# Decoder layer: heads projected before the mixing, and a new order of the early and middle work

**Profiler page.** How to read it: one execution, slowest core, us unless ns; L and a number is a source line. 1 busy time by engine, 2 the same in 40 slices (tenths; PEclk the granted TensorE clock), 3 DMA queues, 4 the chain that set the end, 5 groups by cost and what they waited for, 6 DMA issues and landing times.

```text
span 60.7 us, 1033 instructions; the slowest of 8 cores (58.8 to 60.7 us)
## 1 busy us (share of the span) xinstructions
PE 49.0 (81%) x364; PEld 32.0 (53%) x364; DVE 26.4 (44%) x124; ACT 17.7 (29%) x39; POOL 20.7 (34%) x36
## 2 busy tenths in 40 slices
PE   4999559999785469879969999979899999799100
PEld 1337426676545169466647677865645444587000
DVE  0006729274940494192022868171224449702430
ACT  0281111426017502647355453310300062220000
POOL 4921693008999500006900283514000400000220
PEclk9999999999999955899999999999999999999995
DMA  0687899999898200000000000000000000000002
GB/s 0 205 249 113 224 263 342 311 324 330 324 394 346 103 5 0 0 0 0 11 0 0 0 0 0 0 0 0 0 0 0 0 0 0 0 11 0 0 0 86
DMA packets 2452, 5.52 MB, mean 91 GB/s; under 512 B 400, under 2 KB 1552, under 8 KB 2064
## 3 DMA queue, kind: packets, MB, share of 16 engines
q1 hardware_dynamic: 1872, 5.05, 26.2%
q10 hardware_dynamic: 576, 0.42, 2.6%
HBM read 5.33 MB, written 0.13 MB: 90 GB/s over the span
## 4 chain that ended last, share of the span: by engine, by line
PE 66%; DMA 12%; ACT 5%; issue 5%; DVE 4%; ACTq 2%; POOLq 1%; POOL 0%; DVEq 0%
PE t_bank L384 40%; PE s_bank L384 19%; DMA xw_sb<-xwT 12%; ACTq L271 2%; PE t_bank L524 2%; PE s_bank L540 2%; ACT qkx L289 1%; ACT prob L315 1%; DVE masked L707 1%; PE t_bank L548 1%; ACT v_sb L299 1%; POOLq L46 1%; ACT o_tr L337 1%; DVE x L847 1%; DVE q_m L716 1%
## 5 line engine op out<-in xcount | busy, mean ns | idle before, releaser
L707 DVE CUSTOM_DVE_ANT_0 masked<-s_bank,masks 128x128 bf16<-128x128 f32 (+1 forms) x32 | 9.4, 353 | 2.4 <-DMA masks<-mask_in 1.5
L384 PE MATMUL s_bank<-k_m,q_m 32*128 32x128 f32 (+1 forms) x64 | 7.7, 392 | 2.7 <-DVE maxima L707 1.8
L384 PE MATMUL t_bank<-q_m,k_m 32*128 32x256 f32 (+1 forms) x64 | 8.6, 401 | 0.5 <-DVE q_m L716 0.5
L315 ACT ACTIVATE prob<-t_bank 128x768 f32<-128x768 f32 x8 | 6.5, 810 | 7.9 <-PE t_bank L384 7.9
L384 PEld LDWEIGHTS t_bank<-q_m,k_m 32*128 32x128 f32 x64 | 6.4, 218 | 1.6 <-DVE q_m L716 0.8
L384 PEld LDWEIGHTS s_bank<-k_m,q_m 32*128 32x128 f32 x64 | 4.6, 219 | 4.4 <-issue 4.3
L220 POOL TENSOR_TENSOR rms<-ss,half_power 128x4 f32<-128x4 f32 x4 | 4.1, 1019 | 7.3 <-DVE ss L737 7.3
L716 DVE TENSOR_TENSOR q_m<-t_bank,q_m 128x256 f32<-128x256 f32 x4 | 1.7, 425 | 8.6 <-PE t_bank L524 8.6
L210 POOL TENSOR_SCALAR q_m<-q_raw,small 128x128 f32<-128x128 f32 x6 | 4.7, 792 | 1.5 <-ACT q_raw L283 1.5
L610 PE MATMUL s_bank<-const-bfloat16-1.0 128*128 128x512 bf16 x10 | 4.1, 589 | 0.8 <-PEq L914 0.8
L384 PE MATMUL t_bank<-wd_sb,hT 128*128 128x256 f32 x16 | 4.0, 384 | 0.3 <-ACT hT L341 0.3
(11 more groups left out here) (115 smaller groups left out, 86.2 us busy)
## 6 DMA issues: line engine op xcount, KB each, us to landing
wg_sb<-wgT SPq DMA_DIRECT2D x1, 1024.0 KB, 11.7
wu_sb<-wuT SPq DMA_DIRECT2D x1, 1024.0 KB, 13.3
wd_sb<-wdT SPq DMA_DIRECT2D x1, 1024.0 KB, 15.0
x_tr<-xT SPq DMA_DIRECT2D x1, 256.0 KB, 3.0
wk_sb<-wkT SPq DMA_DIRECT2D x2, 128.0 KB, 5.3
wv_sb<-wvT SPq DMA_DIRECT2D x1, 256.0 KB, 7.3
wo_by_out<-woN SPq DMA_DIRECT2D x1, 256.0 KB, 7.6
wo_sb<-woT SPq DMA_DIRECT2D x1, 256.0 KB, 8.5
```

Source lines behind the costliest of these rows:

```text
L315: nc.scalar.activation(prob[:, quad, heads], t_bank[:, heads, 0:SEEN], ACT.Exp, scale=SCALING).then_inc(exp_done, 1)
L384: return nc.tensor.matmul(out_ap, lhsT, rhs, start=start, stop=stop, skip_group_check=True)
L707: ins = nc.vector.tensor_tensor_reduce(masked[:, r, cols], s_bank[:, r, cols], mask, 1.0, LOWEST, ALU.add, ALU.max, maxima[:, quad, late, ...
```

**Timings so far.**

| | us |
|---|---|
| median of 3 timings (lowest, highest) | 70.68 (62.54, 71.65) |
| the profiled execution's own time | 62.54 |
| its span, slowest core (all cores) | 60.7 (58.8 to 60.7) |
| PE busy | 49.0 (81%) |
| DVE busy | 26.4 (44%) |
| POOL busy | 20.7 (34%) |
| ACT busy | 17.7 (29%) |
| chain that ended last: PE, DMA, ACT, DVE | 66%, 12%, 5%, 4% |

**Computes.**

```python
# x (4, 256, 256), ctx (4, 256, 128); 16 heads, each with two maps of head size 8, causal
q = (x @ Wq.T).reshape(B, T, 32, 8); k = (x @ Wk.T).reshape(B, S, 32, 8); v = (x @ Wv.T).reshape(B, S, 16, 16)
attn = softmax(q k^T / sqrt(8) + causal).reshape(B, 16, 2, T, S)
attn = attn[:, :, 0] - lam * attn[:, :, 1]
o = rms_norm(attn @ v) * g * (1 - LAMBDA_INIT)
x = layernorm(x + o @ Wo.T)

energy = (Wq2 ctx + bq) (Wk2 ctx + bk)^T                  # 256 x 256 per sequence
x = layernorm(x + x mixed over its 256 channels by softmax(energy))

x = layernorm(x + (silu(x @ Wg.T) * (x @ Wu.T)) @ Wd.T)   # hidden size 1024
```

**Change tried.** The output weights are no longer mixed. The heads' output is projected onto the residual, transposed (`residual`, `heads_projected`, in `zT_banks`), copied to SBUF (`z_tr`), and then mixed (`mixed_transposed`). The layouts with tokens on partitions, which only the variances and the final residual need, come from products with the identity (`tokens`, `tokens_mixed`). The loads of `woN` (256 KB) and of x by token (128 KB) fall away, the causal mask of the maxima comes with `small`, and the loads from `wo` on wait for `xw` and `wv`. The second key projection, the values and the maxima's transposes stand elsewhere in TensorE's order, the transposed scores of quads 2 and 3 are issued four heads at a time, the transposes of the maxima have several banks, and VectorE takes the maxima in another order. The first two transposes of h stand ahead of the last product with `wu`. Warm-up products: 8 for 10. Tensor declarations, semaphores and the preparation on the host are cut here.

```diff
-WARM_UP = 10
+WARM_UP = 8
...
-        mT_bank, aT_bank = t_bank[:, 2], t_bank[:, 0]
-        mixed_banks = (t_bank[:, 2], t_bank[:, 3])
-        u_bank, uT_banks, oT_bank, y_bank = t_bank[:, 0], (t_bank[:, 1], s_bank[:, 0]), s_bank[:, 1], t_bank[:, 2]
+        mT_banks, aT_bank = (t_bank[:, 2], s_bank[:, 2], t_bank[:, 2], s_bank[:, 3]), s_bank[:, 1]
+        zT_banks = (t_bank[:, 2], t_bank[:, 3])
+        u_bank, uT_banks, oT_bank, z_bank = t_bank[:, 0], (t_bank[:, 1], s_bank[:, 0]), s_bank[:, 1], t_bank[:, 2]
         gate_banks, up_banks = (t_bank[:, 3], s_bank[:, 0]), (t_bank[:, 1], s_bank[:, 2])
...
             load(x_tr[:], xT, "x")
             load(wk_sb[:, 0], wkT[:, 0], "wk0")
-            load(wq_sb[:, 1], wqT[:, 1], "wq1")
-            load(masks[:].rearrange("p a k -> p (a k)").bitcast(U16), mask_in, "mask")
             load(wk_sb[:, 1], wkT[:, 1], "wk1")
             load(wv_sb[:], wvT, "wv")
-            load(wo_by_out[:], woN, "wo_by_out")
+            load(steps[:].rearrange("p a k -> p (a k)").bitcast(U16), steps_in, "steps")
+            sp.wait_ge(loaded["xw"], 16)
+            sp.wait_ge(loaded["wv"], 16)
             load(wo_sb[:], woT, "wo")
-            load(x_tok[:], x, "x_tok")
...
             load(wq_sb[:, 0], wqT[:, 0], "wq0")
             load(small[:], small_in, "small")
+            load(wq_sb[:, 1], wqT[:, 1], "wq1")
             load(ctx_tr[:], ctxT, "ctx")
...
             queries_out(1)
+            keys_out()
             context_out()
-            keys_out()
...
-            mixed_copy(0)
             pv_copy(3)
-            mixed_copy(1)
             heads_out(0)
             heads_out(1)
+            act.wait_ge(zT_ready, 1)
+            nc.scalar.activation(z_tr[:, 0], zT_banks[0][:, 0:OWN], ACT.Copy).then_inc(zT0_out, 1)
             act.wait_ge(uT_ready, 1)
...
             def transposed_need(quad, pair):
                 pe.wait_ge(m_added, quad + 1)
+                pe.wait_ge(loaded["steps"], 16)
                 if quad > 0:
                     pe.wait_ge(exp_done, 2 * quad - pair)
                 elif pair == 1:
                     pe.wait_ge(x_out, 2)
+                    pe.wait_ge(k_raw_out, 1)
                 else:
                     pe.wait_ge(v_out, 1)
                     pe.wait_ge(e_exp, TB)
-                if (quad, pair) == (2, 0):
-                    pe.wait_ge(aT_out, TB)
             def both(pair, quad, t_pair):
                 a, c = 2 * pair, 4 * quad + 2 * t_pair
                 scores_need(pair)
                 transposed_need(quad, t_pair)
+                if pair == 5:
+                    pe.wait_ge(m_added, 2)
                 early_scores(a)
                 early_scores(a + 1)
                 first_keys(c)
...
                 late_scores(2 * pair)
                 late_scores(2 * pair + 1).then_inc(s_ready, 1)
-            def transposed(quad, pair):
-                c = 4 * quad + 2 * pair
-                transposed_need(quad, pair)
-                first_keys(c)
-                first_keys(c + 1)
-                second_keys(c)
-                second_keys(c + 1)
-                for part in range(2):
-                    causal_steps(c, part)
-                    mm = causal_steps(c + 1, part)
-                mm.then_inc(st_ready, 1)
+            def transposed(quad):
+
+                transposed_need(quad, 0)
+                heads = [4 * quad + r for r in (2, 3, 0, 1)]
+                for head in heads:
+                    first_keys(head)
+                for head in heads:
+                    second_keys(head)
+                for head in heads:
+                    causal_steps(head, 0)
+                for head in heads:
+                    mm = causal_steps(head, 1)
+                    if head % 2:
+                        mm.then_inc(st_ready, 1)
             def maxima_transposed(quad):
                 pe.wait_ge(s_max, 2 * quad + 2)
...
                     pe.wait_ge(ident_made, 1)
                     pe.wait_ge(maxima_zeros, 1)
                     pe.wait_ge(k_raw_out, 1)
-                else:
-                    pe.wait_ge(exp_done, 2 * quad - 1)
+                elif quad == 2:
+                    pe.wait_ge(exp_done, 3)
                 for a in range(2):
-                    mm = nc.tensor.transpose(mT_bank[:, blk(a)], maxima[:, quad, a], ident[:])
+                    mm = nc.tensor.transpose(mT_banks[quad][:, blk(a)], maxima[:, quad, a], ident[:])
                 mm.then_inc(mT_ready, 1)
             def times_v(quad):
                 pe.wait_ge(exp_done, 2 * quad + 2)
                 pe.wait_ge(s_max, 7 if quad < 2 else PAIRS)
+                if quad == 1:
+                    pe.wait_ge(aT_out, TB)
                 pe.wait_ge(v_out, 1)
                 for r in range(4):
                     add(s_bank[tile(r), quad, 0:2 * P], v_sb[:, 0, 4 * quad + r], prob[:, quad, r, 0:2 * P], start=True)
...
             def pv_transposed(quad):
                 pe.wait_ge(pv_out[quad], 1)
+                pe.wait_ge(m_added, QUADS)
                 for m in range(2):
                     mm = nc.tensor.transpose(s_bank[:, quad, 2 * OWN + P * m:2 * OWN + P * m + P], pv_sb[:, quad, m].rearrange("p a t -> p (a t)"), ident[:])
                 mm.then_inc(pvT_ready, 1)
             def cross_transposed():
                 pe.wait_ge(a_ready, TB)
-                pe.wait_ge(exp_done, 4)
+                pe.wait_ge(s_max, 7)
                 for i in range(TB):
                     for j in range(TB):
                         mm = nc.tensor.transpose(aT_bank[:, T * j + P * i:T * j + P * i + P], e_sb[:, i, blk(j)], ident[:])
                 mm.then_inc(aT_ready, 1)
-            def weights_mixed(e):
-                pe.wait_ge(mix_ready, TB)
-                pe.wait_ge(loaded["wo_by_out"], 16)
+            def residual():
+
                 pe.wait_ge(exp_done, 2 * QUADS - 1)
-                for a in range(EB):
-                    mm = add(mixed_banks[e][:, 0:T], wo_by_out[:, a, blk(e)], mix[:, a], start=(a == 0), stop=(a == EB - 1))
-                mm.then_inc(mixed_ready, 1)
-
-            def residual_mixed():
-                pe.wait_ge(exp_done, 2 * QUADS)
                 pe.wait_ge(x_own_out, 1)
-                for n in range(EB):
-                    add(u_bank[:, 0:E], x_own_sb[:, n], mix[:, n], start=(n == 0))
-
-            def residual_transposed():
-                pe.wait_ge(combined[0], 2)
                 for m in range(EB):
-                    for n in range(EB):
-                        add(uT_banks[m][:, 0:OWN], mix[:, n, blk(m)], x_own_sb[:, n], start=(n == 0))
+                    add(zT_banks[m][:, 0:OWN], ident[:], x_own_sb[:, m], start=True)
             def heads_transposed(e):
                 pe.wait_ge(o_ready, 2 * e + 2)
                 nc.tensor.transpose(oT_bank[:, blk(e)], o_tok[:, blk(e)], ident[:]).then_inc(oT_ready, 1)
-            def heads_mixed(e):
+            def heads_projected(e):
                 pe.wait_ge(oT_out, e + 1)
-                pe.wait_ge(mixed_out, e + 1)
+                pe.wait_ge(wo_scaled, e + 1)
                 for m in range(EB):
-                    mm = add(uT_banks[m][:, 0:OWN], wo_mixed[:, e, blk(m)], o_tr[:, e], stop=(e == EB - 1))
+                    mm = add(zT_banks[m][:, 0:OWN], wo_sb[:, e, blk(m)], o_tr[:, e], stop=(e == EB - 1))
                     if e == EB - 1:
-                        mm.then_inc(uT_ready, 1)
-                add(u_bank[:, 0:E], o_tr[:, e], wo_mixed[:, e], stop=(e == EB - 1)).then_inc(u_ready, 1)
-
-            def output_projection(e):
-                pe.wait_ge(wo_scaled, e + 1)
-                pe.wait_ge(mixed_out, 1)
-                add(y_bank[:, 0:E], o_tr[:, e], wo_sb[:, e], start=(e == 0), stop=(e == EB - 1)).then_inc(y_ready, 1)
-
-            def hidden(w, bank, half):
+                        mm.then_inc(zT_ready, 1)
+
+            def mixed_transposed():
+                pe.wait_ge(mix_ready, TB)
+                pe.wait_ge(exp_done, 2 * QUADS)
+                pe.wait_ge(zT0_out, 1)
+                pe.wait_ge(zT1_out, 1)
+                for m in range(EB):
+                    for n in range(EB):
+                        mm = add(uT_banks[m][:, 0:OWN], mix[:, n, blk(m)], z_tr[:, n], start=(n == 0), stop=(n == EB - 1))
+                    mm.then_inc(uT_ready, 1)
+
+            def tokens():
+
+                for m in range(EB):
+                    mm = add(z_bank[:, blk(m)], z_tr[:, m], ident[:], start=(m == 0), stop=True)
+                mm.then_inc(z_ready, 1)
+
+            def tokens_mixed():
+
+                pe.wait_ge(uT0_out, 1)
+                pe.wait_ge(uT1_out, 1)
+                for m in range(EB):
+                    mm = add(u_bank[:, blk(m)], u_tr[:, m], ident[:], start=(m == 0))
+                mm.then_inc(u_ready, 1)
+
+            def hidden(w, bank, half, blocks=range(EB)):
                 cols = slice(F // 2 * half, F // 2 * half + F // 2)
```

(131 more changed lines are left out.)

**Effect.** Faster: a run takes 5.2% less time than it did.

The changed kernel takes 59.65 us in the median of 13 timings (59.03 to 62.29). Its ratio to the kernel before is 0.948, with a 95% interval of 0.940 to 0.955: 5.2% faster. The ratio compares undisturbed executions, of which the kernel before had few: three of its 14 timings were 62.5 to 63.0 us and ten 69.9 to 72.0, so its median, 70.62 us, fell by 11 us.

What follows compares the result with a forecast made beforehand. TensorE was taken to bound the kernel, its matmuls carrying about 60% of the chain of waits. Terms 2.8 + 1.4 - 1.3 + 0.4 = 3.3 us off 62.54 us gave 59.2 us, range 57.0 to 67.5 us.

Steps and rivals of the forecast that it cites:

- Early waits: Early stage: of 3.1 us of TensorE waits (xw_sb, v_sb copy, score maxima) about 2.5 us back, plus 0.3 us for half clock.
- Middle: Mixed output weights and wide residual go; last pv transposes start 1.3 to 2 us sooner, counted 1.4 us for delayed exps.
- batches of four heads: Middle: issuing each quad's transposed scores as one batch delays its exps, so 1.4 us is counted of 1.3 to 2 us.
- Tail: After the output projection begins: a second projection-copy-product round costs roughly 1.3 us more.
- second projection-copy-product round: Tail: 0.35 us exposed copy, 0.87 us and 0.44 us of products, less 0.43 us; roughly 1.3 us more.
- The h transposes ahead of the last up product: Tail: first two h transposes moved earlier hide the 0.35 us wait before down and a little more: 0.4 us back.
- The half-clock stretch before: Early stage, after the longest wait: running on without that wait may return up to 1 us more, counted 0.3 us.
- The start and the range: Whole kernel: 3.3 us off the profiled 62.54 us; range 57.0 to 67.5 us, wide upward for two timings near 71 us.

**Why the prediction's sum came close by luck and its steps failed.**

The forecast took 3.3 us off the profiled execution's 62.54 us, to 59.2 us; 59.65 us was measured, and the ratio of 0.948 is 3.3 us of 62.54. That the sum held is luck. By the stage means the gains were counted 0.9 us too low in the early stage and 2.3 us too low in the middle, and the losses 1.8 us too low in the tail and 0.7 us behind it. The steps that failed are named below: the tail was counted at full clock, four heads at a time were counted as a loss only, and the earlier transposes of h were counted as a gain.

The main cause of the gain is the new order. The loads, the early order and the maxima's banks alone, with everything else as before, brought the kernel to 59.4 us. With the rest of the new order as well, and the mixed output weights kept, it took 57.5 us on the same chip and 57.4 us on another. Leaving out the mixed weights, which is what the change is named for, made that kernel slower: 59.65 us against 57.35 us on the same chip.

*Early waits, 2.8 us expected.* The step was that the waits of 0.81, 0.89 and 1.43 us for the context's weights, the values' copy and the maxima go, and a half-clock stretch with them. The stage shrank by 3.7 us in the mean of the cores (20.4 to 16.7), and by 3.4 us with the early part alone. The mechanism was right and the size low: waits that the forecast had not counted went too, 0.35 us for the maxima at 15 us and 0.4 to 0.6 us for the exps before the cross transposes, and one of 0.61 us for the folded maxima came.

*Middle, 1.4 us expected.* This step failed in size and in its account. The stage up to the last heads transpose shrank by 3.7 us (15.8 to 12.2), and leaving out the mixed weights was the smaller share: 1.0 us, from 13.2 us with them to 12.2 us without, though 3.5 us of products went. The order gave 2.8 us, 16.0 to 13.2. The prediction charged the batches of four heads with later exps and gave them no credit, but four heads took 1.09 us where two had taken 1.07, about 2 us over two quads, and a wait of 0.52 us for the folded maxima went too.

*Tail, 1.3 us of loss expected.* This step failed by the clock. It counted a second projection-copy-product round with products at full clock. The way from the last heads transpose to the first gate product grew by 3.1 us (1.8 to 4.9). Of that, 1.6 us is the round itself, as with full clock it took 3.4 us; the copy was exposed for 0.47 us and not 0.35. The other 1.5 us is the clock, which no term of the sum held. With the mixed products gone TensorE had nothing to do while VectorE combined the heads; on the slowest core it waited 1.2 and 1.1 us for them and 0.4 us for each copy, was busy for 1.60 of the 4 us from 32 us on, and the granted clock went to 0.50 (the lower of its two levels, 1.2 GHz) until about 40 us. Ten products without use in those two waits kept the clock at 1.00 on all eight cores, with every other product as it was, and shortened this way by 1.5 us; the kernel took 57.56 us instead of 59.65. That is shown, not argued. The page "TensorE: Matmul & The Clock Gate" of the Trainium skill, section "HAM oscillation — how this bites in real kernels", describes waits for transfers between bursts of matmuls that bring the clock to half each time. Here the waits are for VectorE and shorter than the page's, and the traces agree: 0.50 with the waits empty and 1.00 with them filled.

*The h transposes ahead of the last up product, 0.4 us of gain expected.* This step failed. The last stage grew from 16.9 to 17.2 us; 0.2 us of that is half clock carried over from the tail, as it was 17.0 us with the clock kept full. So the swap gained nothing: the wait of 0.35 us for the first copy went, but one of 0.22 us for a later copy came, since the late up product delays the last hidden tiles. With the mixed weights back the transposes had to wait 0.88 us for the first hidden tiles, and the same swap cost 1.1 us of the last stage, 18.0 against 16.9 us.

*The half-clock stretch before.* It was counted with 0.3 us. In three of the eight cores of the kernel before the clock was halved around 22 to 24 us, in none at that place after. It was traded for one of some 3 to 7 us on every core, between 31 and 41 us.

*The start and the range.* The sum was taken off the lowest of three timings, and the range went up to 67.5 us because the other two were near 71. Measured from the median of the kernel before, 70.62 us in 14 timings, a forecast of 59.2 us promised 16%, three times the 5.2% of the comparison, and no stage above explains that median, as their sum is 3.3 to 4.0 us. No trace of an execution near 70 us was taken, but each core's span and mean granted clock are known for 14 more timings of the kernel before, on the two chips of the experiments. Thirteen of them took 69.6 to 74.6 us. In each of these, one to three cores took 67.5 to 72.8 us at a clock of 0.79 to 0.85, and all others 58.9 to 63.5 us at 0.94 to 1.00. So the long executions go with a lowered clock on single cores; in which stage it falls and what starts it stays open. They were gone with the early order alone: its four timings lay between 58.9 and 59.5 us, with every core at 0.98 to 1.00, while in the same rounds the kernel before took 70.8 us in the median.

**What to carry to other kernels.**

Before taking work off an engine, ask what it did meanwhile: on TensorE, products that fill a wait for another engine may be worth more than their removal, as here, where the empty wait lowered the clock for the dependent chain behind it; where the work must go, some products without use in its place can win that back. Count a dependent round (product, copy, product) at the end of a stage by its waits and at the clock that the wait before it leaves. Put products that use different row groups of the array together in as large sets as their PSUM banks allow, and move a consumer forward only after looking at what its input waits for. Where the timings of one kernel fall into two groups, look at the clocks of its cores in both before choosing the one to forecast from.

**What the hardware showed that was not expected.**

Products of 32 rows on four different row groups took as long as on two: four heads (24 records) 1.09 us, two heads (12 records) 1.07 us, both at a granted clock of 1.00. The Trainium skill's page "TensorEngine Tiling (Array Packing)", section "Key Properties", says that different tiles can execute in parallel; the trace agrees for four row groups.

The clock fell on all eight cores in both executions of the changed kernel that were profiled, though from 6 us on no wait was longer than 1.22 us. On core 6 of the second it fell at 31.1 us: TensorE had waited 1.21 us for the heads and 0.37 us for a copy, with a transpose and 0.7 us of products around the second wait, and the next long wait had not begun. In the kernel before it fell behind waits of 0.89 and 1.43 us, 1.5 us apart, on three cores of eight only. Once down, it stayed at half through some 4 us of nearly unbroken products: on the slowest core of the first execution PE was busy for all of the 2 us between 38 and 40 us at 0.50.
